# Grid step from the exponent bits, and the last batch's output path in halves

**Profiler page.** One profiled execution on the slowest core, in us unless ns is written; L12 is line 12 of the kernel. 1 busy time (PEld: TensorE's weight loads), 2 busy tenths in 40 slices (PEclk: granted clock), 3 DMA queues, 4 the chain that ended last, 5 costly groups with the idle time before them and its releaser, 6 DMA issues.

```text
span 818.9 us, 19990 instructions
## 1 busy us (share of the span) xinstructions
PE 738.1 (90%) x6547; PEld 542.6 (66%) x6547; DVE 554.6 (68%) x1075; ACT 467.6 (57%) x806; POOL 450.2 (55%) x1174
## 2 busy tenths in 40 slices
PE   4699999998999989999999989999899999999851
PEld 3467767766686667866677666866677666776641
DVE  5754756777658776768667776577757786467636
ACT  4456755565646657467555656466664675556410
POOL 4146754556635665457655566456654576556820
PEclk9889999999999999999999999999999999999985
DMA  8300000000100001000000001000010000000000
GB/s 174 65 14 2 1 2 1 2 2 2 40 0 0 0 0 39 0 0 0 18 22 0 0 0 39 0 0 0 0 39 0 0 0 15 13 2 1 1 27 13
DMA packets 16069, 11.04 MB, mean 13 GB/s; under 512 B 1470, under 2 KB 15294, under 8 KB 15924
## 3 DMA queue, kind: packets, MB, share of 16 engines
q1 hardware_dynamic: 15366, 8.66, 4.2%
q0 software_dynamic: 640, 1.69, 1.2%
HBM read 8.26 MB, written 2.10 MB: 13 GB/s over the span
## 4 chain that ended last, share of the span: by engine, by line
PE 65%; DVE 19%; issue 6%; ACT 5%; POOL 2%; SPq 1%; DMA 1%; DVEq 0%; ACTq 0%; POOLq 0%
PE ps_scores L809 18%; PE ps_heads L824 10%; PE ps_work L847 8%; PE ps_work L862 7%; PE ps_work L755 6%; PE ps_work L757 4%; PE ps_work L756 4%; PE ps_work L836 3%; DVE qn L1132 2%; DVE tmp L1072 2%; ACT k_hi L615 2%; PE ps_work L834 1%; ACT r_s L600 1%; PE ps_work L884 1%; ACT v_sb L644 1%
## 5 line engine op out<-in xcount | busy, mean ns | idle before, releaser
L481 POOL TENSOR_SCALAR_AFFINE_SELECT probs<-probs 128x128 f32<-128x128 f32 (+1 forms) x512 | 131.2, 294 | 282.4 <-ACT probs L577 279.2
L577 ACT ACTIVATE probs<-ps_scores 128x1024 f32<-128x1024 f32 (+2 forms) x192 | 170.0, 886 | 82.1 <-PE ps_scores L809 81.5
L505 POOL TENSOR_TENSOR added<-added,probs 128x258 f32<-128x258 f32 (+2 forms) x384 | 165.0, 436 | 20.1
L824 PE MATMUL ps_heads<-probs,v_sb 128*64 128x512 f32 (+4 forms) x1280 | 156.9, 389 | 2.4 <-POOL probs L481 2.4
L824 PEld LDWEIGHTS ps_heads<-probs,v_sb 128*64 128x64 f32 x1280 | 82.0, 136 | 82.8 <-issue 69.9
L495 POOL TENSOR_TENSOR added<-probs 128x386 f32<-128x386 f32 x128 | 117.1, 936 | 0.0
L1115 DVE TENSOR_REDUCE ss<-sq 128x16 f32<-128x1024 f32 x64 | 77.9, 1217 | 45.2 <-ACT sq L589 45.2
L600 ACT ACTIVATE r_s<-ps_work 128x512 f32<-128x512 f32 x64 | 38.3, 599 | 122.8 <-PE ps_work L836 122.7
L809 PE MATMUL ps_scores<-q_hi,k_hi 64*128 64x512 f32 (+4 forms) x640 | 105.1, 324 | 0.0
L809 PE MATMUL ps_scores<-q_hi,k_lo 64*128 64x512 f32 (+4 forms) x640 | 94.0, 289 | 0.0
L809 PE MATMUL ps_scores<-q_lo,k_hi 64*128 64x512 f32 (+4 forms) x640 | 93.9, 289 | 0.0
(11 more groups left out here) (142 smaller groups left out, 1455.1 us busy)
## 6 DMA issues: line engine op xcount, KB each, us to landing
x_in<-in_L_attn_x_dram SPq DMA_DIRECT2D x8, 256.0 KB, 3.1
x<-in_L_attn_x_dram SPq DMA_DIRECT2D x8, 256.0 KB, 3.0
out_dram<-g_s SPq DMA_DIRECT2D x8, 256.0 KB, 2.4
heads<-in_L_attn_Wkv_dram SPq DMA_DIRECT2D x2, 512.0 KB, 5.8
k_rows<-in_krows_dram POOLq DMA_DIRECT2D x2, 493.9 KB, 13.3
heads<-in_L_attn_Wq_dram SPq DMA_DIRECT2D x1, 512.0 KB, 8.2
wout_sb<-in_L_attn_Wout_dram SPq DMA_DIRECT2D x1, 512.0 KB, 7.6
k_rows<-in_krows_dram POOLq DMA_DIRECT2D x2, 164.6 KB, 8.4
```

Source lines behind the costliest of these rows:

```text
L481: last = pool.affine_select(out=tk, in_=tk, compare_op=ALU.is_ge, fill=0.0, base=0, pattern=[[1, width]], channel_multiplier=-1)
L505: pool.tensor_tensor(a[:, at:], a[:, at:], p[:, PCOL[kt]:PCOL[kt] + QN[kt]], ALU.add) \
L577: act.activation(probs_sb[v % 2][:, :, p0:p0 + CW[j]], ps_scores[:, k % 4:k % 4 + 2, 0:CW[j]], ACT.Exp) \
L824: mm = pe.matmul(ps_heads[HALF[half], Q0[kt]:], v_sb[:, kt, h0:h0 + DH], probs[u % 2][half][:, PCOL[kt]:PCOL[kt] + QN[kt]], start=(kt == 0 ...
```

**Timings so far.**

| what | before |
|---|---|
| median of three runs | 820.86 us (819.15 to 820.98) |
| the profiled execution | 820.54 us, span 818.9 us |
| busy share of the span: TensorE, VectorE, ScalarE, GpSimd | 90%, 68%, 57%, 55% |
| the chain of work that ended last, by engine | TensorE 65%, VectorE 19%, issue 6%, ScalarE 5%, GpSimd 2% |
| end of the last TensorE work of the attention part | 790.84 us |
| end of the last VectorE instruction | 816.17 us |

**Reference program.**

```python
x = x + _layernorm(_L0_attn_ref(_layernorm(x), ...))      # (8, 512, 128)
x = x + _layernorm(_L0_ffn_ref(_layernorm(x), weight, bias))

# _L0_ffn_ref: blocks of 32 features share a scale, values go to a 6-bit grid
scales = jnp.maximum(jnp.max(jnp.abs(blocks), axis=-1) / 7.5, eps)
q = _nearest_on_grid(blocks / scales[..., None], _GRID)   # steps 1/8, 1/4, 1/2 for |v| < 2, < 4, up to 7.5
xd = (xq * xs[..., None]).reshape(x2.shape)
wd = (wq * ws[..., None]).reshape(w2.shape)               # the weights likewise
out = xd @ wd.T + bias
```

**Modification.** The grid step is taken by masking the exponent bits of the scaled value, then a maximum with 1 and a factor 1/16, in two VectorE operations with a wait after each, in place of a square, two comparisons and an addition. This holds for the weights, for every batch in the loop, and for the tail. In the tail, the output projection goes to two banks and signals each half; the last scaling, the transposes, their copies (now on ScalarE), the linear layer and the store go in halves of 256 columns; the bias is put into the two result banks by a matmul of a row of ones, ahead of the linear layer, which adds to it. Once the scaled values are there, TensorE also gets twelve matmuls into a bank that nobody reads. Semaphores, step counts and the larger tile of ones are left out below.

```diff
         uses = [("wd", 0) if k[0] == "xd" else k for k in uses if k[0] not in ("y", "f")]
     if last:
         uses = [k for k in uses if k[0] != "xT" and not (k[0] == "v0" and u == 7)]
-        if u == 7 and table is MIDDLE:
-            uses = uses + [("yl", 0)]
+        if u == 7 and table in (MIDDLE, LATE):
+            uses = uses + [("yl", 0 if table is MIDDLE else 1)]
     return uses
...
                     load_x1(c.b)
 
             def tail(c):
-                sp.wait_ge(out_ready, B)
-                store(B - 1)
-                sp.wait_ge(out_stored, 16 * B)
+                for k in range(2):
+                    sp.wait_ge(out_ready, B + k)
+                    sp.dma_start(out_t[B - 1, :, 2 * k:2 * k + 2, :],
+                                 out_sb[:, 256 * k:256 * k + 256].rearrange("p (t d) -> p t d", d=DIM)).then_inc(out_stored, 16)
+                sp.wait_ge(out_stored, 16 * (B + 1))
 
             every_batch(sp, prologue, body, tail)
...
             def tail(c):
                 root_sum(c, PAIRS - 1)
-                for k in range(3):
+                for k in range(2):
                     rstd_of(fvar_ready, (B - 1) * 3 + k, fvar, flnv, fvar_ln, frstd, frstd_ready)
+                for k in range(2):
+                    act.wait_ge(xd_turned, k + 1)
+                    act.activation(xdT[:, 256 * k:256 * k + 256], ps_scores[:, k, 0:256], ACT.Copy) \
+                        .then_inc(xd_copied, 1)
+                rstd_of(fvar_ready, (B - 1) * 3 + 2, fvar, flnv, fvar_ln, frstd, frstd_ready)
 
             every_batch(act, prologue, body, tail)
...
                     if what == "y":
                         project_out(c, t)
                     if what == "yl":
-                        o = use_work(c, "yl", 0)
+                        o = use_work(c, "yl", t)
                         pe.wait_ge(headed, c.pair(PAIRS - 2))
-                        for i in range(TT):
-                            add_out(o[:, 128 * i:128 * i + 128], i, range(PAIRS - 2), True)
+                        for i in range(2):
+                            add_out(o[:, 128 * i:128 * i + 128], 2 * t + i, range(PAIRS - 2), True)
                     if what == "xd":
                         turn_xd(c, c.b - 1)
                     if what == "wd":
...
             def tail(c):
 
-                o = ps_work[:, 0, :]
                 weigh(c, PAIRS - 1)
                 sums(c, PAIRS - 1)
                 for v in (PAIRS - 2, PAIRS - 1):
                     pe.wait_ge(headed, c.pair(v) + 1)
-                    for t in range(TT):
-                        mm = add_out(o[:, 128 * t:128 * t + 128], t, [v], True)
-                mm.then_inc(y_summed, 1)
-                turn_xd(c, B - 1)
-                linear(c)
+                    for k in range(2):
+                        for i in range(2):
+                            mm = add_out(ps_work[:, k, 128 * i:128 * i + 128], 2 * k + i, [v], True)
+                        if v == PAIRS - 1:
+                            mm.then_inc(y_summed, 1)
+                pe.wait_ge(exped, B * PAIRS * 2 * NC)
+                f = (ps_heads, ps_scores[:, 3, :])
+                for k in range(2):
+                    for i in range(2):
+                        pe.matmul(f[k][:, 128 * i:128 * i + 128], ones_sb[0:1, :], bias_sb[0:1, :],
+                                  start=(i == 0), stop=False)
+                pe.wait_ge(step, DVE_STEPS_PRO + DVE_STEPS_FIRST + (B - 2) * DVE_STEPS_LOOP + DVE_STEPS_SCALED)
+                for i in range(12):
+                    pe.matmul(ps_scores[:, 2, 0:128], ident[:], bias_sb[:], start=True, stop=True)
+                for k in range(2):
+                    pe.wait_ge(xd_ready, B + k)
+                    for i in range(2):
+                        at = 256 * k + 128 * i
+                        mm = pe.transpose(ps_scores[:, k, 128 * i:128 * i + 128], xd[:, at:at + 128], ident[:])
+                    mm.then_inc(xd_turned, 1)
+                for k in range(2):
+                    pe.wait_ge(xd_copied, k + 1)
+                    for i in range(2):
+                        at = 256 * k + 128 * i
+                        mm = pe.matmul(f[k][:, 128 * i:128 * i + 128], xdT[:, at:at + 128], wdT[:], start=False, stop=(i == 1))
+                    mm.then_inc(f_summed, 1)
 
             every_batch(pe, prologue, body, tail)
...
             def evacuated(c, *key):
                 return work_evacuated[c.w(*key)[1]]
 
-            def layer_stats(src, st, agg, v, ready):
+            def layer_stats(src, st, agg, v, ready, filled_tiles=None):
 
                 for t in range(TT):
+                    if filled_tiles is not None:
+                        dve.wait_ge(filled_tiles, t // 2 + 1)
                     stepped(dve.bn_stats(st[:, t, :], src(t)))
                 settle(apart=True)
                 for t in range(TT):
...
             def quantise_step(width):
 
-                gx, gs, gh, gy = (g[:, 0:width] for g in (g_x, g_s, g_h, g_y))
-                stepped(dve.tensor_tensor(gs, gx, gx, ALU.mult))
-                settle()
-
-                stepped(dve.tensor_scalar(gh, gs, 4.0, 1 / 16, ALU.is_ge, ALU.mult))
-                stepped(dve.tensor_scalar(gy, gs, 16.0, 2 / 16, ALU.is_ge, ALU.mult))
-                settle()
-                stepped(dve.scalar_tensor_tensor(gh, gh, 1 / 16, gy, ALU.add, ALU.add))
+                exponent, gh = g_h[:, 0:width].bitcast(mybir.dt.int32), g_h[:, 0:width]
+                stepped(dve.tensor_scalar(exponent, g_x[:, 0:width].bitcast(mybir.dt.int32), 0x7F800000, None,
+                                          ALU.bitwise_and))
+                settle()
+                stepped(dve.tensor_scalar(gh, gh, 1.0, 1 / 16, ALU.max, ALU.mult))
                 settle()
 
             def quantise_round(width):
...
             def tail(c):
                 finish_heads(c, PAIRS - 2)
                 finish_heads(c, PAIRS - 1)
-                dve.wait_ge(y_summed, 1)
-                y = ps_work[:, 0, :].rearrange("p (t d) -> p t d", d=DIM)
-                layer_stats(lambda t: y[:, t, :], fstats, fmv, fvar, fvar_ready)
+                def tiles_of(banks):
+                    return lambda t: banks[t // 2][:, 128 * (t % 2):128 * (t % 2) + 128]
+
+                y = tiles_of((ps_work[:, 0, :], ps_work[:, 1, :]))
+                layer_stats(y, fstats, fmv, fvar, fvar_ready, y_summed)
                 finish_x1(B - 1, y)
                 start_xd(B - 1)
+                assert own.k == DVE_STEPS_SCALED, own.k
                 quantise_step(N)
                 quantise_round(N)
                 quantise_ties(N)
-                quantise_end(N, xd_ready)
-                evacuate(c, [("xd", 0)])
-                finish_f(c)
-                finish_out(B - 1)
+                stepped(dve.scalar_tensor_tensor(g_y[:], g_s[:], -2.0, g_y[:], ALU.mult, ALU.add))
+                settle()
+                for k in range(2):
+                    half = g_y[:, 256 * k:256 * k + 256]
+                    dve.tensor_tensor(blocks(half), blocks(half), spread(scl[:, 8 * k:8 * k + 8], 8), ALU.mult) \
+                        .then_inc(xd_ready, 1)
+                f = tiles_of((ps_heads, ps_scores[:, 3, :]))
+                layer_stats(f, fstats, fmv, fvar, fvar_ready, f_summed)
+                dve.wait_ge(frstd_ready, (B - 1) * 3 + 3)
+                for k in range(2):
+                    tiles, cols = slice(2 * k, 2 * k + 2), slice(256 * k, 256 * k + 256)
+                    for t in (2 * k, 2 * k + 1):
+                        last = dve.tensor_scalar(tmp[:, t, :], f(t), fmv[:, t, 0:1], frstd[:, t:t + 1],
+                                                 ALU.subtract, ALU.mult)
+                    stepped(last)
+                    settle()
+                    dve.tensor_tensor(out_sb[:, cols], flat(tmp)[:, cols], flat(x1)[:, cols], ALU.add).then_inc(out_ready, 1)
 
             every_batch(dve, prologue, body, tail)
     return nc
```

More of the change, by code:

```diff
@@ L122 @@
             [("kT", PAIRS), ("qT", PAIRS)]]
-USES_TAIL = [[], [("xd", 0), ("f", 0)], [("sum", PAIRS - 1)]]
+USES_TAIL = [[], [], [("sum", PAIRS - 1)]]
 TURN = 2
@@ L212, in wait_apart @@
         eng.sem_inc(carrier, 1)
-DVE_STEPS_PRO, DVE_STEPS_FIRST, DVE_STEPS_LOOP = 20, 30, 58
+DVE_STEPS_PRO, DVE_STEPS_FIRST, DVE_STEPS_LOOP = 20, 28, 56
+DVE_STEPS_SCALED = 63
 def layer(nc, ins, out):
@@ L240, in layer @@
         ones2 = sb("ones2", [128, 128])
-        ones = sb("ones", [128, DH])
+        ones_sb = sb("ones", [128, 128])
+        ones = ones_sb[:, 0:DH]
         w_q, w_k, w_v = (split(n, [128, H * DH]) for n in ("w_q", "w_k", "w_v"))
@@ L323, in layer @@
         null_in, null_ln, null_r_ready = sem("null_in"), sem("null_ln"), sem("null_r_ready")
+        xd_turned, xd_copied, f_summed = sem("xd_turned"), sem("xd_copied"), sem("f_summed")
         wd_ready, null_ready = sem("wd_ready"), sem("null_ready")
@@ L458, in _ @@
```

(18 more changed lines are left out.)

**Estimate beforehand.** It took TensorE to pace the loop and one chain, nearly all VectorE, to bound the tail from 790.84 us. About 4.0 us from the tail plus 1.2 from the loop made 5.2 us, so 815.6 us, range 812.0 to 817.8.

**Effect.** The kernel now needs 1.3% less time.

The changed kernel took 809.48 us (median of four runs, 804.91 to 813.44), the kernel before 820.00 us (median of four, 816.33 to 820.98). The ratio formed from the single runs is 0.9865, with a 95% interval of 0.9826 to 0.9904 (the quotient of the two medians is 0.987): faster by 1.0 to 1.7%, about 11 us. The forecast was 815.6 us with a range of 812.0 to 817.8 us: the right direction, and half of the size. The spans of the profiled executions, 818.9 and 807.8 us, differ by 11.1 us and the medians by 10.5, so the two traces can be set side by side.

A forecast was written before the change was run, and what follows sets the result against it.

The forecast's parts named there:

- The loop: Six loop batches: TensorE's wait for the normed input's low part vanishes, but only 0.2 us a batch, about 1.2 us, counted.
- the next queries: Loop: ScalarE delivers them only at 661.46 us, VectorE splits from 661.66, just before TensorE needs them; limits gain to 1.2 us.
- The extra matmuls: Tail: the twelve matmuls were given nothing, since 3.16 us of work had left the clock at 0.50.
- the case that it were raised: Tail: with the clock raised, transposes and linear layer would fall towards 0.66 and 1.16 us, 1.3 us more gained.
- The grid step in the tail: Tail: four operations of 2.25 us become two of 0.43 us each, 0.92 us with waits; 1.3 us go.
- The halves and the bias: Tail: working in halves with the bias laid ahead, from projection statistics to last store, gains 2.6 us in sum.
- the projection's statistics: Tail: statistics of the projection's first half run while the second half is multiplied, gaining 0.45 us.
- from the last scaling over the transposes and the linear layer to the end of its statistics: Tail: this stretch falls from 6.4 to 4.1 us in halves with the bias gone, so 2.3 us go.
- the last norm: End of the tail: the final norm in halves costs 0.35 us more on VectorE, since it now reads banks.
- the store: End of the tail: the smaller last store gives back some 0.2 us.

**Why the prediction was wrong in size.**

The main cause of the measured gain is the shorter grid step in the loop: it stood on VectorE in front of the low part of the next batch's normed input, for which TensorE sat idle 5.1 us in six batches, 0.84 us each. With the new grid step alone, put into the kernel before, that idle time was zero, and the loop took 6.0 us less once the stretches at half clock are taken off; with the old grid step put back into the changed kernel it was 5.0 us again, and the loop gained nothing. The rest of the 11.1 us between the profiled spans is the tail, 5.1 us: 1.3 from the grid step, 2.6 from the halves and the bias laid ahead, 1.2 from the clock that the extra matmuls raised. The forecast summed to 5.2 us; of the 5.9 us that it lacks, 4.8 are in the loop and 1.2 in the extra matmuls.

- **The loop, forecast 1.2 us, measured about 6.** This is the step that failed. I saw the wait of 5.1 us and that the change would remove it, and then cut it to a fifth, because ScalarE delivers "the next queries" only at 661.46 us, just before TensorE takes up scores. But the queries that VectorE splits in a step belong to the following step's scores: the code has `split_q(c, u + 1)` in step `u`. In the trace after, the scores start at 656.30 us, while ScalarE's high part of those queries ends at 656.45 and VectorE starts on their low part only at 656.56. What bounds the loop there next is the same low part of the normed input: it now starts 0.03 us after ScalarE's high part of that input, where before it started 1.00 us after it. That leaves at most 0.13 us a batch, since from the transposes to the projection that reads the low part it is 0.54 us now (1.50 before), and 0.41 from transposes to projection at most other places of the kernel. Moving one operation of 0.69 us behind the low part in the kernel before, with none saved, took 3.9 us off the loop; so it is the place in VectorE's order that pays, and not the smaller amount of VectorE work.
- **The extra matmuls, forecast 0, measured 1.2 us.** I inferred from 3.16 us of TensorE work at clock 0.50 that the twelve matmuls would not raise it either. They keep TensorE busy for 5.45 us, and the clock of the transposes and the linear layer behind them was 1.00; without them it was 0.50 and the tail 1.2 us longer. The size that I named for the case that it were raised, 1.3 us, was close. The Trainium skill says in "TensorE: Matmul & The Clock Gate", section "What's actually happening", that the clock gate goes by how busy TensorE has been recently; these two runs, 1.00 with and 0.50 without the matmuls, agree.
- **The grid step in the tail, forecast 1.3 us, measured 1.3.** Both new operations took 0.43 us, the price of the comparison that they were read from, although one works on integers.
- **The halves and the bias, forecast 2.6 us in sum, measured 2.6.** The tail with the new grid step but whole took 28.7 us, and in halves without the extra matmuls 26.1. The parts, read from the traces of these two kernels: 0.39 us at the projection's statistics (forecast 0.45), 2.17 from the last scaling over the transposes and the linear layer to the end of its statistics (2.3), 0.44 lost on the last norm (0.35) and 0.48 won on the store (0.2). The mechanism was right; that the sum fits to the tenth is in part luck, because the larger gain on the store offsets the other three.

Put right, the same sum is 6.0 + 1.3 + 2.6 + 1.2 = 11.1 us, which is the difference of the two profiled spans; both of them had 10.2 us of the loop at half clock. Left open: what makes the clock fall in the loop, and why at other places in each execution.

**What to carry to other kernels.**

When a wait on the bottleneck engine is about to go, ask what would end next there, and follow that candidate by its index and not by its name: the same tile may be the operand of a later step. An engine at two thirds of busy time still sets the pace where one operation of low urgency stands in its order ahead of one that the bottleneck waits for; changing that order alone, at no saving in work, can pay most of what a cheaper operation pays, as it paid 3.9 of 6.0 us here. In a serial tail, TensorE work without a use can be worth its place if it is off the chain and real work follows right behind it at the higher clock, as it was worth 1.2 us here.

**What the hardware showed that was not expected.**

The granted clock also fell to 0.50 in the middle of the loop. This is the windows view of the kernel before, around such a dip:

```profile
347.00:350.40 3.40, 2.15 (x31) 1.87 (x31) 3.18 (x12) 2.00 (x3) 1.04 (x5) 1.00 0.00 0
350.40:353.80 3.40, 3.40 (x18) 2.98 (x18) 0.80 (x2) 1.02 (x1) 2.78 (x8) 0.50 0.00 0
353.80:357.20 3.40, 3.40 (x28) 1.96 (x26) 1.99 (x3) 2.44 (x7) 0.54 (x2) 0.99 0.00 0
```

TensorE was busy for 2.15 of 3.40 us just ahead of it and throughout the dip itself. The dip cost about 1.5 us: the pair of heads in which it fell took 12.58 us, and 11.09 in the changed kernel, which had no dip there. The six profiled executions had between 6.8 and 17.0 us of such time in the loop, at different places, which is worth up to 4.5 us between two executions and as much as a part of this change. The mean granted clock of the timed runs shows the same over whole executions: in 19 runs of the kernel before, the span went from 812.5 to 813.6 us at a mean clock of 0.979 to 822.5 and 823.9 us at 0.963 (correlation -0.99). An estimate from these numbers: 0.016 less in the mean over 818 us is 26 us more at half clock, which at 1.5 us for each 3.4 us makes 11.5 us, about the 10 us between the two ends. So the time at half clock, as far as such a comparison can show it, accounts for nearly all of the scatter between executions of this kernel.

The same VectorE operation has two prices. The view by line and shape, six loop batches after (line, engine, operation, tiles, count, busy us, mean ns, idle before):

```profile
L1206 DVE TENSOR_SCALAR g_h<-g_x 128x512 int32<-128x512 int32 x6 | 6.4, 1074 | 0.0
L1209 DVE TENSOR_SCALAR g_h<-g_h 128x512 f32<-128x512 f32 x6 | 5.9, 978 | 0.2
```

In the tail, where GpSimd is idle, each took 0.43 us; in the loop they ran beside GpSimd's additions and took 1.07 and 0.98. The two comparisons of the old grid step, the same kind of operation on the same shape, show it within one loop, before:

```profile
L1177 DVE TENSOR_SCALAR g_h<-g_s 128x512 f32<-128x512 f32 x6 | 5.9, 977 | 0.2
...
L1178 DVE TENSOR_SCALAR g_y<-g_s 128x512 f32<-128x512 f32 x6 | 2.5, 414 | 0.0
```

In all six batches the first ran beside GpSimd's additions and took 0.98 us; the second began after these had ended and took 0.41 (in the sixth, GpSimd's additions ended at 658.30 us and the second comparison began at 658.50). The square in front of them was stretched likewise, to 1.34 us from 0.69. The Trainium skill says in "SBUF — State Buffer", section "SBUF: two separate sides", that VectorE, for operations in a two-port mode or with two inputs in SBUF, and GpSimd share a pair of ports under an exclusive lock that is held for a whole instruction; the two prices here fit that, and no run took GpSimd's work away to show the lock itself.
